# An LSTM step on one core: tanh of gate g taken as a doubled sigmoid, gates i and g in one PSUM bank with one summing, one activation and a scan of three elements

**Profile.** How to read it: one execution, slowest core, us unless ns; L and a number is a source line. 1 busy time by engine, 2 the same in 40 slices (tenths; PEclk the granted TensorE clock), 3 DMA queues, 4 the chain that set the end, 5 groups by cost and what they waited for, 6 DMA issues and landing times. The chain is left out here.

```text
span 18370.6 us, 643253 instructions
## 1 busy us (share of the span) xinstructions
PE 12297.5 (67%) x239756; PEld 9656.6 (53%) x239809; DVE 10787.4 (59%) x66506; ACT 7132.3 (39%) x37521; POOL 3468.5 (19%) x3746
## 2 busy tenths in 40 slices
PE   0207988767777777777777777777777777635566
PEld 0103345456666666666666666666666666523344
DVE  7406878755555555555555555555555555654453
ACT  0008953234444444444444444444444444310011
POOL 1777777500000000000000000000000000027722
PEclk9999988855555555555555555555555555567778
DMA  0000023300000000000000000000000000013322
GB/s 22 16 2 5 2 58 102 82 7 3 3 3 3 3 3 3 3 3 3 3 3 3 3 3 3 3 3 3 3 3 3 3 3 3 2 47 105 101 75 83
DMA packets 217640, 361.68 MB, mean 20 GB/s; under 512 B 94508, under 2 KB 151808, under 8 KB 214018
## 3 DMA queue, kind: packets, MB, share of 16 engines
q0 software_dynamic: 141456, 251.78, 5.5%
q1 hardware_dynamic: 58066, 57.37, 1.0%
q10 hardware_dynamic: 15264, 13.90, 0.2%
HBM read 272.13 MB, written 50.67 MB: 18 GB/s over the span
## 5 line engine op out<-in xcount | busy, mean ns | idle before, releaser
L899 PE MATMUL bank<-h_parts,w_lo 128*128 128x1 f16 x100000 | 4536.5, 166 | 1666.7 <-DVE h_parts L1015 1666.7
L1003 DVE TENSOR_REDUCE gate_in<-bank 128x2 f32<-128x10 f32 x25000 | 3381.4, 166 | 2719.3 <-PE bank L905 2719.3
L899 PEld LDWEIGHTS bank<-h_parts,w_lo 128*128 128x128 f16 x100000 | 3644.6, 105 | 2242.6 <-DVE h_parts L1015 2208.4
L905 PE MATMUL bank<-h_parts,w_hi 128*128 128x2 f16 x100000 | 4204.2, 166 | 0.0
L831 ACT ACTIVATE sig_f<-gate_in 128x2 f32<-128x2 f32 x6250 | 1272.3, 204 | 6096.3 <-DVE gate_in L1003 6096.3
L905 PEld LDWEIGHTS bank<-h_parts,w_hi 128*128 128x128 f16 x100000 | 3633.3, 104 | 0.0
L913 PE MATMUL bank<-xp,ident_b 128*128 128x6 bf16 x25000 | 1744.9, 178 | 1651.7 <-DVE gate_in L1003 1468.9
L913 PEld LDWEIGHTS bank<-xp,ident_b 128*128 128x128 bf16 x25000 | 1245.7, 109 | 2312.2 <-DVE gate_in L1003 2139.5
L879 POOL COPY B<-h_rows 128x256 f32 (+1 forms) x49 | 19.4, 396 | 12093.5 <-DVE h_rows L1016 12093.5
L1015 DVE TENSOR_TENSOR h_parts<-sig_o,tan_c 128x2 f16<-128x2 f32 x6250 | 1025.3, 164 | 1682.0 <-ACT tan_c L839 1682.0
L837 ACT ACTIVATE sig_o<-gate_in 128x2 f32<-128x2 f32 x6250 | 1269.8, 203 | 571.2
(11 more groups left out here) (313 smaller groups left out, 14283.6 us busy)
## 6 DMA issues: line engine op xcount, KB each, us to landing
xe<-dispatched SPq DMA_DIRECT2D x106, 128.0 KB, 2.0
expert_out<-yb ACTq DMA_DIRECT2D x106, 128.0 KB, 1.9
ar_e<-ar_table,SE POOLq DMA_INDIRECT x832
rows<-gat_table,SE POOLq DMA_INDIRECT x832
fe<-feat_table,SE POOLq DMA_INDIRECT x832
sorted_edges<-B POOLq DMA_INDIRECT x782, 2.1
gat_table<-hrow SPq DMA_DIRECT2D x49, 130.0 KB, 1.9
feat_table<-B SPq DMA_DIRECT2D x1, 6272.0 KB, 19.7
```

Source lines behind the costliest of these rows:

```text
L899: m(bG[n][:, h * SUMS:h * SUMS + 1], w_lo[:, k, n * KD + h, :], h_parts[:, k, 0:1], start=False, stop=False, skip_group_check=True)
L905: ins = m(bG[n][:, h * SUMS:h * SUMS + 2], w_hi[:, k, n * KD + h, :], h_parts[:, k, :], start=False, stop=k == KD - 1, skip_group_check=True)
L1003: v.tensor_reduce(gate_in[:, n, :], bG[n][:, 0:KD * SUMS].rearrange("p (h c) -> p h c", c=SUMS), AX.X, ALU.add).then_inc(summed[n], 1)
```

**Timings so far.**

- time, median of 3: 18385.97 us (18375.93 to 18386.25)
- profiled execution: own time: 18372.57 us
- its span: 18370.6 us
- mean granted TensorE clock: 0.622
- busy: PE, PEld, DVE: 12297.5, 9656.6, 10787.4 us
- busy: ACT, POOL: 7132.3, 3468.5 us

**Computes.**

```python
def step(carry, xp):                    # xp = W_ih x_t + b_ih + b_hh, 4 x 256 values
    h, c = carry
    gates = xp + h @ W_hh.T
    i, f, g, o = jnp.split(gates, 4, axis=-1)
    c = jax.nn.sigmoid(f) * c + jax.nn.sigmoid(i) * jnp.tanh(g)
    h = jax.nn.sigmoid(o) * jnp.tanh(c)
    return ((h, c), h)
_, hs = jax.lax.scan(step, (h0, c0), jnp.swapaxes(x_proj, 0, 1))
```

**Modification.** Gates are ordered f, i, g, o. The weights and biases of g are scaled by 128 rather than 64, so that the same activation, sigmoid with scale 1/64, gives sigmoid(2g). The bank of i takes g's columns too: 20 columns are summed by one instruction, and one activation of four values puts the two of i and the two of g into the scan's operands. The scan has three elements for each half: sigmoid(2g); twice that minus 1, which is tanh(g); and i * tanh(g) + f * c. The products with h keep their count and their places in the order of work; the identity matmuls are three instead of four. The rest of the diff is the setting up of the constants and of the split scaling.

```diff
-                        s.activation(scan_add[:, :, 0], gate_in[:, 1, :], ACT.Tanh, scale=1 / W_SCALE)
-                        e.wait_ge(summed[2], t + 1)
-                        s.activation(scan_by[:, :, 1], gate_in[:, 2, :], ACT.Sigmoid, scale=1 / W_SCALE).then_inc(scan_ready, 1)
-                        e.wait_ge(summed[3], t + 2)
+                        s.activation(i_and_g, gate_in[:, 1:3, :], ACT.Sigmoid, scale=1 / W_SCALE).then_inc(scan_ready, 1)
+                        e.wait_ge(summed[2], t + 2)
                         s.activation(sig_o[:, :], gate_in[:, 3, :], ACT.Sigmoid, scale=1 / W_SCALE)
                         e.wait_ge(cell, t + 1)
-                        s.activation(tan_c[:, :], scan_out[:, :, 1], ACT.Tanh).then_inc(tanh_cell, 1)
+                        s.activation(tan_c[:, :], c_old, ACT.Tanh).then_inc(tanh_cell, 1)
...
+                    def cell_of(n, h):
+
+                        return bG[(0, 1, 1, 3)[n]], ((n == 2) * KD + h) * SUMS
...
                     def high(n):
                         for h in range(KD):
+                            bank, at = cell_of(n, h)
                             for k in range(KD):
-                                ins = m(bG[n][:, h * SUMS:h * SUMS + 2], w_hi[:, k, n * KD + h, :], h_parts[:, k, :],
+                                ins = m(bank[:, at:at + 2], w_hi[:, k, n * KD + h, :], h_parts[:, k, :],
                                         start=False, stop=k == KD - 1, skip_group_check=True)
-                        ins.then_inc(gates[n], 1)
+                        if n != 1:
+                            ins.then_inc(gates[(0, None, 1, 2)[n]], 1)
...
-                        for n in range(4):
-                            m(bG[n][:, 0:KD * SUMS].rearrange("p (h c) -> p c h", c=SUMS)[:, 2:SUMS, :], ident_b[:, :],
-                              xp[r][:, :, u, n * KD:(n + 1) * KD], start=True, stop=False, skip_group_check=True)
+                        for n, wide in ((0, KD), (1, 2 * KD), (3, KD)):
+                            m(bG[n][:, 0:wide * SUMS].rearrange("p (h c) -> p c h", c=SUMS)[:, 2:SUMS, :], ident_b[:, :],
+                              xp[r][:, :, u, n * KD:n * KD + wide], start=True, stop=False, skip_group_check=True)
...
+                    c.up(v.memset(scan_by[:, :, 1], 2.0))
+                    c.up(v.memset(scan_add[:, :, 1], -1.0))
...
-                        def add_columns(n):
+                        def add_columns(n, at, wide):
                             e.wait_ge(gates[n], t + 1)
-                            v.tensor_reduce(gate_in[:, n, :], bG[n][:, 0:KD * SUMS].rearrange("p (h c) -> p h c", c=SUMS), AX.X, ALU.add).then_inc(summed[n], 1)
-
-                        for n in range(3):
-                            add_columns(n)
+                            v.tensor_reduce(gate_in[:, at:at + wide, :], bG[at][:, 0:wide * KD * SUMS].rearrange("p (n h c) -> p n h c", n=wide, c=SUMS), AX.X, ALU.add).then_inc(summed[n], 1)
+
+                        add_columns(0, 0, 1)
+                        add_columns(1, 1, 2)
                         e.wait_ge(f_ready, t + 1)
-                        v.tensor_tensor(scan_add[:, :, 1], sig_f[:, :], c_old, ALU.mult).then_inc(scan_ready, 1)
-                        add_columns(3)
+                        v.tensor_tensor(scan_add[:, :, 2], sig_f[:, :], c_old, ALU.mult).then_inc(scan_ready, 1)
+                        add_columns(2, 3, 1)
                         e.wait_ge(scan_ready, t * 2 + 2)
 
-                        v.tensor_tensor_scan(flat(scan_out), flat(scan_by), flat(scan_add), 0.0, ALU.mult, ALU.add).then_inc(cell, 1)
+                        v.tensor_tensor_scan(flat(scan_out[:, :, :]), flat(scan_by), flat(scan_add), 0.0, ALU.mult, ALU.add).then_inc(cell, 1)
...
-GATE_ORDER = (1, 2, 0, 3)
+GATE_ORDER = (1, 0, 2, 3)
```

More of the change, by code:

```diff
@@ L755, in build @@
             sig_o = sb("sig_o", [P, KD], ctx=st)
[L757 to L760, removed]
+            scan_in = sb("scan_in", [P, 2, KD, 3], ctx=st)
+            scan_by, scan_add = scan_in[:, 0, :, :], scan_in[:, 1, :, :]
+            scan_out = sb("scan_out", [P, KD, 3], ctx=st)
+            c_old = scan_out[:, :, 2]
+            i_and_g = scan_in[:, :, :, :].rearrange("p a h c -> p (a h c)")[:, 2:10].rearrange("p (q d) -> p q d", d=4)[:, :, 0:4:3]
             tan_c = sb("tan_c", [P, KD], ctx=st)
@@ L774, in build @@
             l5_xp = sem("l5_xp")
-            gates = [sem(f"gates_{n}") for n in "fgio"]
-            summed = [sem(f"summed_{n}") for n in "fgio"]
+            gates = [sem(f"gates_{n}") for n in ("f", "ig", "o")]
+            summed = [sem(f"summed_{n}") for n in ("f", "ig", "o")]
             f_ready = sem("f_ready")
@@ L894, in _ @@
                     e.wait_ge(l5_w, 64)
+                    def cell_of(n, h):
+                        return bG[(0, 1, 1, 3)[n]], ((n == 2) * KD + h) * SUMS
                     def low(n):
                         for h in range(KD):
+                            bank, at = cell_of(n, h)
                             for k in range(KD):
-                                m(bG[n][:, h * SUMS:h * SUMS + 1], w_lo[:, k, n * KD + h, :], h_parts[:, k, 0:1],
+                                m(bank[:, at:at + 1], w_lo[:, k, n * KD + h, :], h_parts[:, k, 0:1],
                                   start=False, stop=False, skip_group_check=True)
@@ L903, in high @@
                         for h in range(KD):
+                            bank, at = cell_of(n, h)
                             for k in range(KD):
-                                ins = m(bG[n][:, h * SUMS:h * SUMS + 2], w_hi[:, k, n * KD + h, :], h_parts[:, k, :],
+                                ins = m(bank[:, at:at + 2], w_hi[:, k, n * KD + h, :], h_parts[:, k, :],
                                         start=False, stop=k == KD - 1, skip_group_check=True)
-                        ins.then_inc(gates[n], 1)
+                        if n != 1:
+                            ins.then_inc(gates[(0, None, 1, 2)[n]], 1)
                     def step(b, u, r):
                         t = b * P + u
-                        e.wait_ge(summed[3], t + 1)
-                        for n in range(4):
-                            m(bG[n][:, 0:KD * SUMS].rearrange("p (h c) -> p c h", c=SUMS)[:, 2:SUMS, :], ident_b[:, :],
-                              xp[r][:, :, u, n * KD:(n + 1) * KD], start=True, stop=False, skip_group_check=True)
+                        e.wait_ge(summed[2], t + 1)
+                        for n, wide in ((0, KD), (1, 2 * KD), (3, KD)):
+                            m(bG[n][:, 0:wide * SUMS].rearrange("p (h c) -> p c h", c=SUMS)[:, 2:SUMS, :], ident_b[:, :],
+                              xp[r][:, :, u, n * KD:n * KD + wide], start=True, stop=False, skip_group_check=True)
                         e.wait_ge(h_first, t + 1)
@@ L981, in _ @@
                     do(v.tensor_tensor(bias_row[:, :, :], bias_row[:, :, :], bias2[:, :, :], ALU.add))
-                    v.tensor_scalar(bias_row[:, :, :], bias_row[:, :, :], W_SCALE, None, ALU.mult)
-                    v.tensor_scalar(wih[:, :, :, :], wih[:, :, :, :], W_SCALE, None, ALU.mult).then_inc(l5_scaled, 1)
-                    do(v.tensor_scalar(whf[:, :, :, :], whf[:, :, :, :], W_SCALE, None, ALU.mult))
+                    for at, by in ((0, W_SCALE), (2 * KD, 2 * W_SCALE), (3 * KD, W_SCALE)):
+                        to = 2 * KD if at == 0 else at + KD
+                        c.up(v.tensor_scalar(whf[:, :, at:to, :], whf[:, :, at:to, :], by, None, ALU.mult))
+                        v.tensor_scalar(bias_row[:, at:to, :], bias_row[:, at:to, :], by, None, ALU.mult)
+                        ins = v.tensor_scalar(wih[:, :, at:to, :], wih[:, :, at:to, :], by, None, ALU.mult)
+                    ins.then_inc(l5_scaled, 1)
+                    e.wait_ge(c.sem, c.now)
                     do(v.tensor_copy(w_hi[:, :, :, :], whf[:, :, :, :]))
                     do(v.tensor_tensor(w_lo[:, :, :, :], whf[:, :, :, :], w_hi[:, :, :, :], ALU.subtract))
-                    c.up(v.memset(scan_by[:, :, :], 0.0))
-                    c.up(v.memset(scan_add[:, :, :], 0.0))
+                    do(v.memset(scan_in[:, :, :, :], 0.0))
+                    c.up(v.memset(scan_by[:, :, 1], 2.0))
+                    c.up(v.memset(scan_add[:, :, 1], -1.0))
                     do(v.memset(scan_out[:, :, :], 0.0))
-                    v.memset(gate_in[:, :, :], 0.0).then_inc(summed[3], 1)
+                    v.memset(gate_in[:, :, :], 0.0).then_inc(summed[2], 1)
                     v.memset(sig_o[:, :], 0.0).then_inc(l5_hist, 2)
@@ L995, in flat @@
                     def flat(t):
-                        return t[:, :, :].rearrange("p h c -> p (h c)")
+                        return t.rearrange("p h c -> p (h c)")
                     def step(b, u, r):
                         t = b * P + u
-                        def add_columns(n):
+                        def add_columns(n, at, wide):
```

(12 more changed lines are left out.)

**Estimate beforehand.** The prediction took the LSTM's chain of 6250 steps as the bound: 10 ns (sum), 4 ns (scan) and 3 ns (activation) make 17 ns a step, cut to 14 ns, 88 us, for about 18472 us, range 18390 to 18515.

**After the run.** Run time went up by 0.76%.

The changed kernel took 18522.18 us (median of 4, 18521.12 to 18525.6), the kernel before 18386.11 us beside it: ratio 1.0076, 95% interval 1.006 to 1.0092. That is 136.1 us more, or 21.8 ns in each of the 6250 steps. It is slower, as forecast, but beyond the forecast range, whose upper end was 18515 us.

What follows compares the result with a forecast made beforehand.

Steps and rivals of the forecast that it cites:

- the sum of the three growths: On the LSTM step's path, the last summing, scan and activation lengthen by 10, 4 and 3 ns, together 17 ns.
- the uncut term: The last summing before the cell update takes 20 columns, not 10: up to 10 ns more per step.
- The sum's term: The last summing before the cell update takes 20 columns, not 10, at 1.03 ns per element: up to 10 ns more.
- The scan's term: The scan of the cell update has 6 elements, not 4, at 2.1 ns each: 4 ns more per step.
- The activation's term: The activation in front of the scan has 4 values, not 2, at 1.5 ns each: 3 ns more per step.
- What is removed is worth nothing: Gate g's summing and activation lie hidden behind TensorE, which delivers a gate every 0.11 us; removing them gains nothing.
- The path: Before the cell update: last w_hi product of the three early gates, that gate's summing, its activation, the scan.
- The rival: ScalarE's 0.11 us spacing delays i's activation; one activation less gains 13 ns per step, 81 us, for 18305 us; faster: 0.11.

**Why the direction was right and the size was not.**

The main cause of the loss of 136.1 us (18386.11 to 18522.18 us) is that the change makes operations on the path of a step wider, while the operations it removes had been hidden. Over half of it is the summing. With the summing of gate i alone widened from 10 to 20 columns the kernel before took 84.7 us more; with g's own bank and sum put back in the changed kernel the loss shrank from 136.1 to 53.8 us, so 82.3 us were given back. With the scan alone at 6 elements instead of 4 it took 36.9 us more, and with the activation alone at 4 values instead of 2 it took 18.2 us more. The three sum to 139.8 us, each with an interval of 15 us or more to either side. The traces say the same of the median step, from one scan to the next: it grew by 20 ns in the changed kernel, and by 13 ns with the sum alone, 7 ns with the scan alone and 0 ns with the activation alone widened. About 11 us of the 136.1 us belong to none of them: in 96 steps instead of 48 the scan began late, for a reason that no trace shows.

The forecast was 14 ns a step, 88 us; measured were 21.8 ns, 136.1 us, beyond the upper end of its range.

- **The step that failed: cutting the sum of the three growths from 17 to 14 ns because "fixed costs may hide some of the short reduce's growth".** Nothing of it was hidden: for 10 more elements the reduce's record grew by 11 ns, from 168 to 179 ns, more than the 10 ns of the uncut term, and the time with that sum alone widened grew by 13.6 ns a step. The uncut 17 ns would have given about 18492 us; the cut gave 18472 us. It makes up 3 of the 7.8 ns that the forecast lacks.
- **The sum's term: undersized.** This is the larger part of the miss. From a reduce of 10 elements and one of 512 the prediction took 1.03 ns per element, up to 10 ns. The record grew by 11 ns and the time by 13.6 ns a step (8.8 to 18.5). The group's mean of 166 ns, which mixes three summings of about 168 ns with one of 159 ns, did no harm here: with 168 ns in its place the slope is 1.02 ns. Why the time grew by 2 to 3 ns more than the record stays open.
- **The scan's term: right for the record, small for the time.** Forecast 4 ns from a scan of 782 elements; the record grew by 4 to 5 ns, from 166 to 171 ns, and the time by 5.9 ns a step (3.2 to 8.8). That run also placed the cell state in steps of three elements, which its other readers take in as well; the two weren't told apart.
- **The activation's term: not settled.** Forecast 3 ns; widened alone it cost 2.9 ns by the median of ten executions, but the one execution in the trace, 16 us faster than that median, ran only 0.6 ns a step slower than before. The record's growth from 201 to 207 ns would have misled: with g left out the same two-value activation is recorded at 203 ns without a slower kernel.
- **The late scans: in no term.** The 48 more of them cost about 11 us, 1.8 ns a step in the mean.
- **What is removed is worth nothing: right in the ordinary step.** The prediction said that the summing and activation of g lay in the shadow of TensorE, which delivers a gate every 0.11 us. With both left out of the kernel before, the time was 18375.72 against 18380.29 us, ratio 0.9997 (0.9988 to 1.0007), the median step was 1933 ns in both, and i's activation still started 0.42 us after f's summing.
- **The path: right.** It was said to run through the last of the early sums, its activation and the scan. The sum and the scan, widened alone, made the kernel clearly slower, the activation only just.
- **The rival.** It said that ScalarE's spacing of 0.11 us holds i's activation back, with 13 ns gained per step. With g left out that activation started 3 ns sooner after its summing had started, and the scan started no sooner: 438.4 against 437.6 ns after it.

That the growths of the three records (11 + 6.4 + 4.4 ns) come to just 21.8 ns is in part luck: the activation's 6.4 ns isn't what the activation cost, and the late scans are in none of them.

The Trainium skill, Perfetto Trace Analysis, section Optimizing Scalar/DVE Operations, says that grouping into larger operations can improve throughput if the engine is saturated, and that where ScalarE and VectorE aren't saturated but cause idle time on other engines, breaking instructions up may let work complete sooner. The second half fits this case: VectorE was busy for 3536.69 of 6100 us in the steady stretch of the changed kernel, TensorE's matmuls waited there for VectorE's new h for 954.0 of 6000 us, and with the joined sum split again 82.3 us came back. No run here had a saturated VectorE in the LSTM. The Trainium skill, VectorE: DVE Perf Modes, section Rules for kernel authors, says of chained operations not to fuse them for performance, and to minimize the number of operations. Here the joined summing, one operation fewer in each of 6250 steps, came with a slower kernel, since the one that went was hidden: that agrees with the first half, and against the second the measurement decides on this path.

**What to carry to other kernels.**

In a serial chain of short operations, ask of each operation whether the chain waits for its end. Joining one that is hidden with one that is not moves the hidden one's elements onto the path. Split a summing so that only the last part to arrive stands on the path; whether pairing the parts that arrive early would gain something was not tried. When costs are a few ns repeated thousands of times, read the length of the very instruction on the path, not its group's mean, and take nothing off without a row that shows the hiding. Look beyond the ordinary step as well: count the steps in which a wait appears that the others don't have.

**What the runs showed of the hardware.**

- VectorE, PSUM source: a reduce of 10 elements was 168 ns and of 20 elements 179 ns, 1.1 ns per element. The time of a step grew by 13.6 ns when this was the only edit. The Trainium skill, Vector Engine (DVE) Microarchitecture Reference, section Measured stream behaviour on trn2, gives 1.0417 ns per column for built-in one- and two-source operations, from streams of 1024 to 8192. The record's 11 ns for 10 more elements is near it; the time's 13.6 ns is above.
- The same reduce was 168 ns in a row of reduces and 159 ns right behind the multiplication of f and c, in one step of the kernel before.
- ScalarE: the same two-value activation was recorded at 201 ns right behind another and at 203 ns with idle time before it, with no difference in the kernel's time that can be told from nothing (18375.72 against 18380.29 us). A change of 2 ns in a record needn't be one on the path.
- PSUM: a 20-column sum took 179 ns whether the 20 columns lay in a bank shared by two gates or were 10 read twice from a gate's own bank. Nothing showed a cost of the shared bank in the length of the sum.
- In 48 of 6250 steps before the scan waited idle for the activation, 0.22 us each; in 96 with gates i and g joined, in 48 again with g's bank and sum put back, and in none with g's sum and activation left out. A step with a late scan was 0.23 to 0.25 us longer. What causes it stays open.
